# Graph kernel on one core: edge blocks padded to 128 instead of 256, sums added tile by tile, scores spread through another matmul

### What is the reference?

```python
h_all = jnp.einsum('nd,rdf->nrf', x, rel_W) + rel_b
msg = h_all[src, edge_type]
agg = jax.ops.segment_sum(msg, dst, num_segments=n)
...
h = jnp.einsum('nd,dhc->nhc', x, W)
a_s = jnp.sum(h * att_src, axis=-1)
a_d = jnp.sum(h * att_dst, axis=-1)
e = jax.nn.leaky_relu(a_s[src] + a_d[dst], NEG_SLOPE)
m = jax.ops.segment_max(e, dst, num_segments=N)
...
ex = jnp.exp(e - m[dst])
denom = jax.ops.segment_sum(ex, dst, num_segments=N)
alpha = ex / (denom[dst] + 1e-16)
out = jax.ops.segment_sum(alpha[:, :, None] * h[src], dst, num_segments=N)
...
fwd = gat_conv(x, src, dst, W_f, att_src_f, att_dst_f, bias_f)
bwd = gat_conv(x, dst, src, W_b, att_src_b, att_dst_b, bias_b)
```

### What was edited?

- The padding is to 128 and not 256 edges: 878 tiles per direction, 220 batches in `gat_edges` where there were 232, and 439 pairs in `relational_edges` where there were 463. Each tile has its own block number (`tile_block`), so two tiles of a pair may belong to different blocks.
- No sum of two tiles in PSUM is left. VectorE adds each tile's sum: 878 additions in `relational_edges` (463 before), and in a batch of `gat_edges` two tiles' additions of four instructions each and six of one (two and two before). The sums of a batch go through four banks of PSUM, four tiles and then four more.
- `relational_edges` keeps three pairs' one-hots and not two, has three PSUM slots, and adds two steps behind the one-hots.
- In `gat_edges` the destination's score is a matmul of the one-hot with all three bf16 parts at once (24 columns, 128 edges at a time) into PSUM, ScalarE copies it to SBUF, and one matmul of a fixed 24x8 selector adds the parts. The score tile in PSUM is single. ScalarE scales seven of eight gathered tiles and VectorE one (four and four before).
- In a step of `gat_edges` TensorE makes the scores, with the eight-row transposed products of the gathered rows, between a batch's first four sums and its later four.
- `relational_nodes` keeps two intermediate tiles in the buffers of its inputs; the block's padding keys and some semaphores are fewer.

```diff
-SG = 2
-SE = SG * P
-NG = (E + NB * (SE - 1)) // SE
-NTILE = NG * SG
+SE = P
+NTILE = (E + NB * (SE - 1)) // SE
...
+def load_blocks(nc, engine, ap, max_val):
+    return nc.values_load_multi_w_load_instructions(ap, engines=[engine], min_val=0, max_val=max_val)[1]
...
 def relational_edges(nc, a, g):
-    RING, RP = 4, 2
+    RING, RP, LAG = 4, 3, 2
+    PR = 2
+    SLOTS_B = 3
+    NPR = NTILE // PR
...
-                if live(k - 1, NG):
-                    b = dve.value_load(group_block[0:1, 0, bass.ds(k - 1, 1)], min_val=0, max_val=NB - 1)
...
-                    dve.wait_ge(s_sum, k)
-                    dve.wait_ge(s_add, k)
-                    at = acc[:, bass.ds(b * W1, W1)]
-                    V.tensor_tensor(at, at, p_sum[:, (u + 1) % RP, D - HD:D - HD + W1], ALU.add).then_inc(s_add, 1)
+                if live(k - LAG, NPR):
+                    q = k - LAG
+                    at = q * PR % BT
+                    blocks = load_blocks(nc, mybir.EngineType.DVE, tile_block[0:1, q * PR // BT, 0, at:at + PR], NB - 1)
...
+                    for j, b in enumerate(blocks):
+                        dve.wait_ge(s_sum, q * PR + j + 1)
+                        dve.wait_ge(s_add, 1 + q * PR + j)
+                        at = acc[:, bass.ds(b * W1, W1)]
+                        V.tensor_tensor(at, at, p_sum[:, (q * PR + j) % SLOTS_B, D - HD:D - HD + W1], ALU.add).then_inc(s_add, 1)
...
 def gat_edges(nc, a, g):
-    ORDER = [0, 2, 1, 3]
-    ADDS = [H, H, 1, 1]
+    ORDER = [0, 4, 1, 5, 2, 6, 3, 7]
+    ADDS = [H, H, 1, 1, 1, 1, 1, 1]
+    OWN = 1
+    SCALED = [4, 1, 5, 2, 6, 3, 7]
+    TURN_AT, KEEP_AT = 3, 5
...
-        p_e = ps(ctx, "p_eE", [P, R2, 512])
+        p_e = ps(ctx, "p_eE", [P, 512])
+        p_part = ps(ctx, "p_partE", [P, 512])
...
+                for n in range(len(SCALED) + 1):
+                    if n == TURN_AT and live(k - AHEAD + 1, NBATCH):
+                        q = k - AHEAD + 1
+                        act.wait_ge(s_expand, q + 1)
+                        if reused(q, 1):
+                            act.wait_ge(s_e, q)
+                        S.copy(turned[:], p_part[0:PH, 0:BE]).then_inc(s_turned, 1)
...
+                    if n < len(SCALED) and live(k - AHEAD - 1, NBATCH):
+                        t, v, w = SCALED[n], (u - AHEAD - 1) % R2, (u - AHEAD - 1) % RING
+                        for c in range(t // BT * H, t // BT * H + H):
+                            at = rows[w][:, t, c % H * HW:(c % H + 1) * HW]
+                            S.activation(at, at, ACT.Copy, scale=weight[:, v, t % BT, c:c + 1]).then_inc(s_msg_act, 1)
...
+                    sums(q, v, w, range(0, BANKS))
                 if live(k, NBATCH):
...
-                    for n in range(GB):
-                        d, j = n % 2, n // 2
-                        for i in range(PARTS):
-                            T.matmul(p_e[0:H2, v, j * GE:(j + 1) * GE], parts_flat[:, bass.ds(blocks[n] * (PARTS * H2) + i * H2, H2)],
-                                     hotT[:, v, d * BE + j * GE:d * BE + (j + 1) * GE], start=(n == 0 and i == 0), stop=False)
+                    for n in range(TB):
+                        j = n % BT
+                        m = T.matmul(p_part[0:PH, j * P:(j + 1) * P], parts_flat[:, bass.ds(blocks[n] * PH, PH)],
+                                     hotT[:, v, n * P:(n + 1) * P], start=(n == 0), stop=(n == TB - 1))
+                    m.then_inc(s_expand, 1)
+                if live(k, NBATCH):
+                    u5 = u % RING
+                    pe.wait_ge(s_turned, k + 1)
+                    if reused(k, 1):
+                        pe.wait_ge(s_diff, k)
+                    T.matmul(p_e[0:H2, 0:BE], sel[:], turned[:], start=True, stop=False)
...
+                if live(k - 3, NBATCH):
+                    sums(k - 3, (u - 3) % R2, (u - 3) % RING, range(BANKS, TB))
```

More of the change, by code:

```diff
@@ L233, in sort_and_project @@
         sign = sb(ctx, "sign", [P, 2])
[L234 to L235 removed]
+        pad_key = sb(ctx, "pad_key", [P, NB], I32)
+        pad_on = sb(ctx, "pad_on", [P, NB])
         xin = sb(ctx, "xinA", [P, 2, D])
@@ L255, in sort_and_project @@
                  "a_rel0 a_rel1 a_keep0 a_keep1")
-        s_w = sems(ctx, " ".join(f"a_w{i}" for i in range(R)))
+        s_w = sems(ctx, "a_w0 a_w1 a_w2_w3_bias")
         s_sort = [s_sort0, s_sort1]
@@ L395, in pad @@
                 link(V.tensor_copy(missing[:], missing_int[:]))
[L396 to L399, removed]
+                link(V.tensor_scalar(pad_on[:], missing[:], row_at[:, 0:1], None, ALU.is_gt))
+                link(V.copy_predicated(runs[:, d, 0, EC:EC + NB].bitcast(I32), pad_on[:].bitcast(I32), pad_key[:]))
                 pairs = runs[:, d].rearrange("p b (c two) -> p b c two", two=2)
@@ L598, in relational_edges @@
         rel_idx, local, in_order = g["rel_idx"], g["local"], g["in_order"]
[L599 to L602, removed]
+        stage = sb(ctx, "stageB", [P, RING, PR], I32)
+        rows = [[sb(ctx, f"rowsB{i}{j}", [P, W1]) for j in range(PR)] for i in range(RING)]
+        hot = sb(ctx, "hotB", [P, RP, PR, P])
+        p_sum = ps(ctx, "p_sumB", [P, SLOTS_B, 1024])
         p_zero = ps(ctx, "p_zeroB", [P, 2, 512])
@@ L621, in relational_edges @@
         s_rows = sems(ctx, " ".join(f"b_rows{i}" for i in range(RING)))
-        OWN_AT, OWN_EVERY = 56, 8
+        OWN_AT, OWN_EVERY = 48, 8
+        assert NTILE % PR == 0 and OWN_AT + NB * OWN_EVERY <= NPR + LAG - 1
         HALF = 24 * 512
@@ L679, in step @@
                 if reused(k, RING):
-                    act.wait_ge(s_rows[u], r * (16 * SG))
-                nc.scalar.copy(stage[:, u], rel_idx[:, bass.ds(k * SG, SG)]).then_inc(s_stage, 1)
+                    act.wait_ge(s_rows[u], r * (16 * PR))
+                nc.scalar.copy(stage[:, u], rel_idx[:, bass.ds(k * PR, PR)]).then_inc(s_stage, 1)
                 if isinstance(k, int) and k == RING - 1:
@@ L694, in step @@
                 if reused(k, RING):
-                    pool.wait_ge(s_sum, k - (RING - 1))
+                    pool.wait_ge(s_sum, (k - RING) * PR + PR)
                     pool.nop(nofuse=True)
-                for j in range(SG):
+                for j in range(PR):
                     nc.gpsimd.indirect_dma_start(
@@ L777, in strips @@
                                          prod.rearrange("p (d h c) -> p d h c", d=2, c=C), AX.X, ALU.add))
-                n = (k - OWN_AT - OWN_EVERY + 1) // OWN_EVERY
-                if 0 <= n < NB and (k - OWN_AT + 1) % OWN_EVERY == 0:
+                n = (k - OWN_AT - OWN_EVERY) // OWN_EVERY
+                if 0 <= n < NB and (k - OWN_AT) % OWN_EVERY == 0:
                     dve.wait_ge(s_self, n + 1)
@@ L783, in strips @@
                     V.tensor_tensor(base[:, n % 2], p_zero[:, n % 2], own_b[:], ALU.add).then_inc(s_self_out, 1)
-                d = (k - 26) // 2
-                if d in (0, 1) and k % 2 == 0:
+                d = (k - 23) // 2
+                if d in (0, 1) and k % 2 == 1:
                     dve.wait_ge(s_before, 16 * (d + 1))
@@ L788, in strips @@
                     link(V.tensor_tensor(before[d], in_order[:, d], before[d], ALU.not_equal))
-                if d in (0, 1) and k % 2 == 1:
+                if d in (0, 1) and k % 2 == 0:
                     V.tensor_scalar(before[d], before[d], NEVER, None, ALU.mult).then_inc(s_fresh, 1)
@@ L819, in step @@
             def step(k, u, r):
[L820 to L828, removed]
+                v = k % RP
+                pe.wait_ge(s_hot, k * PR + PR)
+                pe.wait_ge(s_rows[u], r * (16 * PR) + 16 * PR)
+                for j in range(PR):
+                    t = k * PR + j
+                    if t >= SLOTS_B:
+                        pe.wait_ge(s_add, 1 + (t - SLOTS_B) + 1)
+                    T.matmul(p_sum[:, t % SLOTS_B, D - HD:D], hot[:, v, j], rows[u][j][:, 0:HD], start=True, stop=True)
+                    T.matmul(p_sum[:, t % SLOTS_B, D:D - HD + W1], hot[:, v, j], rows[u][j][:, HD:W1], start=True, stop=True).then_inc(s_sum, 1)
                 n, c = (k - OWN_AT) // OWN_EVERY, (k - OWN_AT) % OWN_EVERY
@@ L1024, in step @@
                     act.wait_ge(s_t3, q + 1)
-                    if reused(q, 1):
-                        act.wait_ge(s_g, q)
-                    S.copy(n3T[:], p_t3[:]).then_inc(s_n3T, 1)
+                    S.copy(n3T[:, (u - 2) % RING], p_t3[:]).then_inc(s_n3T, 1)
                 if live(k, NB):
@@ L1153, in step @@
                 pool.nop(nofuse=True)
-                for n, i in enumerate(ORDER):
+                for n in range(0, TB, 2):
                     if reused(k, RING):
-                        pool.wait_ge(s_sum, (k - RING) * GB + (n + 1))
+                        pool.wait_ge(s_sum, (k - RING) * TB + (n + 2))
                         pool.nop(nofuse=True)
-                    for t in range(i * SG, i * SG + SG):
+                    for t in ORDER[n:n + 2]:
                         nc.gpsimd.indirect_dma_start(
```

(50 more changed lines are left out.)

145 lines of the change are left out of this document (59 added, 86 removed).

### Where does the old version spend its time?

The page is one execution under the profiler, slowest core; times in us unless marked ns, Lnnn a source line. Parts: engine busy times, 40 slices in busy tenths (PEclk is TensorE's granted clock), DMA queues, the critical chain, the costliest instruction groups (busy, mean ns, idle before and its releaser), DMA issues. The chain is left out here.

```text
span 5560.3 us, 91661 instructions
## 1 busy us (share of the span) xinstructions
PE 4835.6 (87%) x23609; PEld 3408.2 (61%) x23609; DVE 3977.6 (72%) x9003; ACT 1995.1 (36%) x7016; POOL 2677.0 (48%) x2794
## 2 busy tenths in 40 slices
PE   9999967888889889999997888888888878878797
PEld 4444445666666667777765666666666666656554
DVE  4988875444444456555549998999899889898943
ACT  7211110000000024444434554455445545544534
POOL 0000037777777710000007777777777777777600
PEclk9999989999999999999998999889998999999998
DMA  3322257777777831111115555555555555555713
GB/s 142 121 102 104 100 172 226 233 235 235 233 232 235 211 91 60 55 61 53 61 42 139 137 137 138 138 136 137 138 138 137 136 137 138 136 137 138 123 46 148
DMA packets 328656, 767.47 MB, mean 138 GB/s; under 512 B 64588, under 2 KB 138076, under 8 KB 321820
## 3 DMA queue, kind: packets, MB, share of 16 engines
q0 software_dynamic: 163168, 497.60, 33.3%
q1 hardware_dynamic: 130348, 174.25, 10.9%
q10 hardware_dynamic: 34704, 90.53, 4.2%
HBM read 643.30 MB, written 118.83 MB: 137 GB/s over the span
## 5 line engine op out<-in xcount | busy, mean ns | idle before, releaser
L1159 POOL DMA_INDIRECT rowsE<-gat_rows,stageE x1856 | 1787.4, 963 | 1510.4 <-ACT stageE L1197 944.3
L698 POOL DMA_INDIRECT rowsB<-rel_rows,stageB x926 | 887.7, 959 | 1081.8 <-ACT stageB L681 780.3
L1377 PE MATMUL p_sE<-rowsE,hotE 128*128 128x260 f32 x3712 | 990.7, 426 | 0.0
L1225 ACT ACTIVATE rowsE<-rowsE,weightE 128x65 f32<-128x65 f32 x3712 | 915.2, 335 | 5.9 <-issue 0.9
L1377 PEld LDWEIGHTS p_sE<-rowsE,hotE 128*128 128x128 f32 x3712 | 767.3, 212 | 134.1
L826 PE MATMUL p_sumB<-rowsB,hotB 128*128 128x256 f32 x1852 | 576.1, 393 | 188.2 <-DMA rowsB<-rel_rows,stageB 98.4
L1397 PE MATMUL p_eE<-ident,rowsE 128*8 128x128 f32 x3712 | 498.3, 293 | 252.1 <-DMA rowsE<-gat_rows,stageE 251.8
L561 PE MATMUL p_oA<-acc,hTA 128*128 128x512 f32 x1568 | 685.6, 593 | 0.2 <-DMA acc<-in_L_gnn_rel_W 0.2
L809 DVE TENSOR_TENSOR acc<-acc,p_sumB 128x513 f32 x463 | 318.9, 689 | 512.2 <-PE p_sumB L827 507.7
L1397 PEld LDWEIGHTS p_eE<-ident,rowsE 128*8 128x8 f32 x3712 | 344.8, 96 | 382.5 <-DMA rowsE<-gat_rows,stageE 288.6
L826 PEld LDWEIGHTS p_sumB<-rowsB,hotB 128*128 128x128 f32 x1852 | 335.8, 192 | 396.9 <-DVE hotB L799 194.8
(11 more groups left out here) (201 smaller groups left out, 6245.6 us busy)
## 6 DMA issues: line engine op xcount, KB each, us to landing
placeE<-local_rows SPq DMA_DIRECT2D x464, 128.0 KB
rel_rows<-acc ACTq DMA_DIRECT2D x49, 1024.0 KB, 3.9
rowsE<-gat_rows,stageE POOLq DMA_INDIRECT x1856
rowsB<-rel_rows,stageB POOLq DMA_INDIRECT x926, 3.9
gat_rows<-tableC ACTq DMA_DIRECT2D x98, 134.0 KB, 1.9
xinA<-in_x SPq DMA_DIRECT2D x49, 256.0 KB, 2.6
turned_rows<-hTA SPq DMA_DIRECT2D x49, 256.0 KB, 4.2
in_order<-turned_rows SPq DMA_DIRECT2D x49, 256.0 KB, 4.6
```

Source lines behind the costliest of these rows:

```text
L698: nc.gpsimd.indirect_dma_start(out=rows[u][j][:, 0:D], out_offset=None, in_=g["rel_rows"], in_offset=bass.IndirectOffsetOnAxis(ap=stage[:, ...
L1159: nc.gpsimd.indirect_dma_start(out=rows[u5][:, t], out_offset=None, in_=g["gat_rows"], in_offset=bass.IndirectOffsetOnAxis(ap=stage[:, u5, ...
L1225: S.activation(at, at, ACT.Copy, scale=weight[:, v, j, H + h:H + h + 1]).then_inc(s_msg_act, 1)
L1377: m = T.matmul(p_s[:, i, 0:TW], hot[:, v, i * SG + j], rows[w][:, i * SG + j, 0:TW], start=(j == 0), stop=(j == SG - 1))
```

### How long did it take before?

| | |
|---|---|
| median of 3 runs | 5552.31 us (5549.87 to 5562.43) |
| profiled execution | 5562.09 us, its span 5560.3 us |
| TensorE busy | 4835.6 us (87%) |
| VectorE busy | 3977.6 us (72%) |
| ScalarE busy | 1995.1 us (36%) |
| GpSimd busy | 2677.0 us (48%) |
| mean granted TensorE clock | 0.951 |

### Did it help?

Slower: a run takes 10.6% more time than it did.

The changed kernel takes 6149.09 us (median of 4 runs, 6141.85 to 6155.2), the kernel before 5557.37 us: a ratio of 1.1062, with a 95% interval of 1.1049 to 1.1075. It is 592 us slower. 5404 us were forecast.

The account below looks back on a forecast made before the run. GpSimd's gathers, 1.27 us each, were taken to bound both edge stages. From 5552 us, 183 us for fewer gathers came off and 35 us for VectorE's delays were added: 5404 us, between 5365 and 5475 us.

Parts of the forecast that it names:

- A stage's length is its count of gathers times 1.27 us, as long as no other engine becomes slower.: Both edge stages: GpSimd's gathers set the pace; fewer gathers save 61 and 122 us, 183 us together.
- VectorE's work of 9.9 us a batch fits under the 10.14 us of eight gathers.: gat_edges: VectorE's 9.2 us a batch, plus 1.5 for four additions, less about 0.8 for a narrower multiplication, stays under GpSimd's pace.
- VectorE already waited for the scaled scores when gathered rows came late, and 0.12 us a batch was added for that.: gat_edges: the single score tile makes late rows harder to absorb than the existing 0.85 us wait; about 25 us in all.
- The first edge stage gains 61 us for its gathers, less 10 for its start.: relational_edges: 926 to 878 gathers save 61 us; VectorE may fall behind in the first fifty pairs, costing 10 us.
- the padding: Both edge stages: gathers fall from 926 to 878 and from 1856 to 1760, 183 us less together.
- the added additions and scalings: gat_edges: four more additions bring VectorE to 9.9 us a batch; twelve more scalings and a copy bring ScalarE to about 8.6.
- the dense stages don't move: Dense stages: their time was expected to stay unchanged, so they add no term to the sum.
- TensorE loses work: TensorE: its work was expected to fall; no size was given.
- The strongest way to slower: gat_edges: VectorE sets the pace at 11.3 us a batch, stage 130 us longer, about 5630 us; slower had chance 0.04.

### Why was the prediction wrong?

- **A stage's length is its count of gathers times 1.27 us, as long as no other engine becomes slower.** The rule was right, its condition failed. GpSimd waited 4.0 us a batch for sums, and gat_edges took 2919.5 us for 1760 gathers where the rule gives 2232. With the bounds checks of the loaded block numbers left out the gathers came every 1.26 and 1.27 us again, and the time was 5404.8 us.
- **VectorE's work of 9.9 us a batch fits under the 10.14 us of eight gathers.** This is the step that failed. The busy time was right (10.0 us measured), but busy time isn't the cycle of an engine. In each batch VectorE's sequencer ran one register load of eight numbers and sixteen register instructions that check them, 2.8 us in one piece behind an operation of 0.47 us, and the engine stood idle 2.2 us. The forecast named the eight loads only in its way to slower, and there without a price of their own.
- **VectorE already waited for the scaled scores when gathered rows came late, and 0.12 us a batch was added for that.** This wait didn't grow, it went (2.6 us in the whole stage); another came, of 1.07 us a batch, for the later sums. The sixteen products that make the scores take 1.9 us at the high level of TensorE's clock and 3.5 us where they ran at the low one, and the later sums stand behind them. Two batches of one trace show what goes with that: 11.8 us around 4005 us, with the products at the high level, and 13.3 us around 4515 us, with them at the low one. That is a pair of moments, not a run of its own, and how much of the loss is the clock's wasn't measured apart. The granted clock of the stage was 0.86 (0.91 before); when both bursts were moved it was 0.99, and VectorE's wait for the sums shrank to 4.2 us in 146 batches.
- **Why the clock fell stays open.** That TensorE waits for VectorE doesn't explain it: this wait was 1.75 us a batch at a clock of 0.86 in the changed kernel, 1.75 us at 0.99 with both bursts moved, and with a second score tile it was gone and the clock 0.80.
- **The main cause of the outcome is the burst of register instructions in front of due work**, and in it the checks of the loaded numbers. With VectorE's load alone moved behind a scan and the one-hots the kernel took 5656 us, 493 less; with TensorE's moved too 5486 us; with the checks left out on both engines and nothing moved 5405 us, 744 less than the 6149 of the change. With TensorE's load moved alone it took 6182 us, and with a second score tile 6095 us, so neither TensorE's burst by itself nor the single tile is it.
- **The first edge stage gains 61 us for its gathers, less 10 for its start.** It gained 7. With the checks left out it took 1147 us and gained 59, so the same kind of burst, there one load and the four register instructions of two checks in front of a pair's two additions, had eaten 52 us, and the 10 us were about 2. Moving this load in front of the next pair's one-hots made the stage slower by 38 us.
- **The terms that held:** the padding (48 and 96 gathers less), the added additions and scalings (VectorE 10.0 us where 9.9 was forecast, ScalarE 8.5 where 8.6 was), and that the dense stages don't move (949 us between the two edge stages where it was 945). That TensorE loses work showed only where its clock stayed high: it was busy 7.6 us a batch without the checks (granted clock 0.97) where it was 8.4 before the change (0.91), but 9.5 us in the changed kernel (0.86).
- **The strongest way to slower** had VectorE set the pace at 11.3 us a batch. The kind was right, the size was not: 13.3 us. It had the slower outcome at a chance of 0.04.

The Trainium skill's "DMA: Bandwidth & Descriptors", in "Latency and other measured facts", puts the floor of a `tensor_load` at about 600 ns. The trace of the kernel after agrees for eight numbers at once, 0.59 us on TensorE; a load of one number in the kernel before took 0.31 us, so it isn't a floor for every load. By that figure the burst would be an estimated 0.6 us, as short as it was in the run without checks; the checks, 8 times 0.29 us, bring it to 2.8 us.

The Trainium skill's "TensorE: Matmul & The Clock Gate", in "What's actually happening", says that the throttled clock is the default, that activity releases it, and that the level follows how busy TensorE has been. The traces show both levels, 1.9 and 3.5 us for the same products, but no run here shows by itself what set them: the granted clock was 0.86 and 0.99 at the same wait of TensorE for VectorE, and 0.80 without that wait.

### What carries over to other kernels?

- Give every engine two numbers per step: its busy time, and the time that its sequencer needs for loads, checks and other register instructions. A profile's busy share leaves the second out; it shows as idle time before an instruction with "issue" as its end, and the lines of the register instructions themselves can be asked for.
- Put such instructions right behind an operation that lasts about as long as they do, in pieces of that size, and not in a burst before work that is due. Here a load and check of four numbers, an estimated 1.5 us from the rows (0.33 and 4 times 0.29 us), left 0.27 us of idle time behind a scan of 1.28 us; the burst of eight left 2.2 us. A check of a number that the kernel has itself clamped can go altogether: that was worth 744 us of 6149 here, and the kernel then took 155 us less than the one before the change.
- When one change gives up what another gains, undo the suspected cost without moving anything first: that run also shows what the other terms of the sum come to.

### What did the runs show of the hardware?

- Register work per block number: a check costs 0.29 us of sequencer time on VectorE (FUSED_REGOPS 0.18 us, SEQ_ASSERT 0.02 us, the rest between them). A load of one number takes 0.31 us on VectorE, of four (the kernels with moved loads) 0.33 us on TensorE, of eight 0.59 us there. A load of two in relational_edges took 0.53 us, so the count of numbers alone doesn't set it.
- Costs on two engines didn't add up. TensorE's burst alone was worth nothing (33 us the other way), and 169 us after VectorE's was gone.
- The level of TensorE's clock counted as much as a wait: the same sixteen products took 1.9 us at a granted clock of 1.00 and 3.5 us at 0.51, in one trace, although TensorE had waited alike before both (1.40 and 1.60 us; 1.28 and 1.76 us).
